# Two attention layers of a small transformer: keys of all tiles turned in one go, value blocks laid out ahead of the tiles

**Trace summary.** How to read it: one execution, slowest core, us unless ns; L and a number is a source line. 1 busy time by engine, 2 the same in 40 slices (tenths; PEclk the granted TensorE clock), 3 DMA queues, 4 the chain that set the end, 5 groups by cost and what they waited for, 6 DMA issues and landing times.

```text
span 522.8 us, 10709 instructions
## 1 busy us (share of the span) xinstructions
PE 423.5 (81%) x3374; PEld 317.2 (61%) x3375; DVE 297.3 (57%) x778; ACT 212.7 (41%) x525; POOL 198.0 (38%) x205
## 2 busy tenths in 40 slices
PE   0358677578899998459997999869999999998873
PEld 0136565257899987347875787536666566656662
DVE  4756776557566646846775106815554545543655
ACT  1246666231344422233552665525444444442221
POOL 4423636202544206761221110553333333204773
PEclk9998878778999989878998999969999999999987
DMA  8401133020344412247000689623333333312443
GB/s 286 101 1 54 64 119 118 0 82 0 83 121 120 101 61 71 66 154 300 0 1 2 181 306 309 219 71 92 104 106 101 101 110 101 100 50 82 130 130 92
DMA packets 29024, 56.08 MB, mean 107 GB/s; under 512 B 5398, under 2 KB 18926, under 8 KB 28998
## 3 DMA queue, kind: packets, MB, share of 16 engines
q1 hardware_dynamic: 23238, 40.00, 22.8%
q0 software_dynamic: 5760, 15.74, 11.5%
HBM read 43.13 MB, written 12.58 MB: 107 GB/s over the span
## 4 chain that ended last, share of the span: by engine, by line
PE 61%; DVE 11%; issue 10%; POOL 10%; DMA 4%; ACT 3%; SPq 0%; DVEq 0%; POOLq 0%; ACTq 0%
PE S L1613 7%; PE b L1569 7%; PE b L1624 6%; PE b L1632 5%; POOL got L594 5%; PE T L1619 3%; PE b L1606 2%; PE b L1392 2%; PE S L1366 2%; PE b L1416 2%; PE S L1416 2%; PE S L1418 2%; PE S L1417 2%; PE S L1585 2%; PE b L1417 2%
## 5 line engine op out<-in xcount | busy, mean ns | idle before, releaser
L584 POOL DMA_INDIRECT rin<-row_table,token_of x48 | 46.0, 958 | 68.6 <-PE b L1606 64.4
L594 POOL DMA_INDIRECT got<-sorted_y,slot x48 | 47.0, 979 | 53.6 <-DMA sorted_y<-ysb 21.3
L369 POOL TENSOR_TENSOR Kbd<-qk,consts_sb 128x1024 f32<-128x1024 f32 x14 | 26.5, 1892 | 60.1 <-ACT qk L658 60.0
L1237 DVE COPY hT<-T 88x256 f32<-88x256 f32 x48 | 20.2, 421 | 48.1 <-PE T L1619 48.1
L1613 PE MATMUL S<-Wf,rT 128*64 x192 | 40.7, 336 | 0.0
L1613 PE MATMUL S<-wG,rT 128*64 128x176 f32 x192 | 40.7, 336 | 0.0
L1569 PE MATMUL b<-rawx 128*128 128x176 f32 (+1 forms) x192 | 40.0, 345 | 0.6 <-ACT Asf L754 0.6
L1624 PEld LDWEIGHTS b<-hT,rdw 88*128 88x128 f32 x192 | 25.0, 190 | 18.1 <-DVE hT L1237 17.7
L1569 PEld LDWEIGHTS b<-rawx 128*128 128x128 f32 x192 | 29.6, 189 | 7.5 <-ACT Wf L760 3.8
L1624 PE MATMUL b<-hT,rdw 88*128 88x128 f32 x192 | 34.1, 300 | 0.0
L584 POOL DMA_INDIRECT r_in<-row_table,token_of x24 | 22.9, 955 | 26.5 <-PE b L1514 23.4
(11 more groups left out here) (271 smaller groups left out, 1174.0 us busy)
## 6 DMA issues: line engine op xcount, KB each, us to landing
rawx<-in_wexp SPq DMA_DIRECT2D x32, 496.0 KB, 5.2
sorted_y<-ysb SPq DMA_DIRECT2D x48, 128.0 KB, 1.7
raw<-in_w SPq DMA_DIRECT2D x8, 745.0 KB, 4.3
sorted_y<-r_y SPq DMA_DIRECT2D x24, 128.0 KB, 1.7
X<-in_x SPq DMA_DIRECT2D x1, 1024.0 KB, 7.3
row_table<-xn_all SPq DMA_DIRECT2D x1, 1024.0 KB, 4.5
row_table<-rows SPq DMA_DIRECT2D x1, 1024.0 KB, 7.7
out<-X SPq DMA_DIRECT2D x8, 128.0 KB, 1.9
```

Of the source, the lines that this page charges most:

```text
L369: return engine.tensor_tensor(Kbd[:, p, :].rearrange("p (b h k) -> p b h k", b=4, h=KG), qk[:, p, C:2 * C].rearrange("p (b k) -> p b k", b ...
L584: g.indirect_dma_start(dst[:, n % NIN, :], None, row_table[:, :], bass.IndirectOffsetOnAxis(ap=L.token_of[:, n:n + 1], axis=0)).then_inc(l ...
L594: g.indirect_dma_start(dst[:, t % NGOT, k * C:(k + 1) * C], None, sorted_y[0:L.NT * P, :], bass.IndirectOffsetOnAxis(ap=L.slot[:, k * T + ...
L1237: v.tensor_copy(hT[:, b, :], T2h[b][0:FB, 0:2 * P]).then_inc(RW["tHe"], 1)
```

**Old kernel.**

- time, median of 3 runs: 523.61 us (521.93 to 523.92)
- the profiled execution's own time: 524.88 us
- its span: 522.8 us
- TensorE matmul busy: 423.5 us (81%)
- TensorE weight load busy: 317.2 us (61%)
- VectorE busy: 297.3 us (57%)
- ScalarE busy: 212.7 us (41%)
- GpSimd busy: 198.0 us (38%)
- moved by DMA: 56.08 MB
- chain that ended last: PE 61%, VectorE 11%, issue 10%, GpSimd 10%, DMA 4%, ScalarE 3%

**Reference program.**

```python
x = x + tanh(g_xattn[0]) * L0_xattn(layernorm(x), ctx, ctx, ...)
x = x + tanh(g_ffn[0])   * L0_ffn(layernorm(x), ...)      # 8 experts, 2 for each token
x = x + tanh(g_xattn[1]) * L1_xattn(layernorm(x), ctx, ...)
x = x + tanh(g_ffn[1])   * L1_ffn(layernorm(x), ...)      # 32 experts, 4 for each token

def L0_xattn(q, k, v, ...):                 # ctx is 64 wide: 4 key/value heads, each serves 4 query heads
    q, k = rms_norm(q, q_norm_w), rms_norm(k, k_norm_w)
    q, k = rope(q), rope(k)
    ...
    scores = einsum('bgnqd,bgkd->bgnqk', qg, k) * scale     # causal, 64 keys
    out = einsum('bgnqk,bgkd->bgnqd', softmax(scores), v)
    return out @ w_out.T

def L1_xattn(q, latent_kv, Wq, Wkv_expand, Wout):           # 16 heads of 16
    qp = q @ Wq.T
    k, v = split(latent_kv @ Wkv_expand.T, 2)
    ...
    return out @ Wout.T
```

**Modification.**

- Keys: `kT` holds the turned keys of all 8 tiles. In layer 0 TensorE turns the 64 columns of rotated keys of all tiles (8 transposes into two banks), and four matmuls of 512 columns with a 0/1 matrix (`CO_REP`, 256 more columns of `consts`) repeat them for the heads. In layer 1 four matmuls of 512 columns make them from `ctx_t`. ScalarE evicts them. The per-tile widening `kx`, its two transposes and the per-tile key matmuls are gone, and `qs` (256 columns) takes the place of `qk` (512). `Kbd` now waits for `kT` and for the scores of two tiles before, no longer for the tile's own `qk`.
- Values: layer 0 reads the blocks for all tiles from memory (`vbd0`, 2.2 MB in two halves, where `ctx_dup` of 0.5 MB was read). Layer 1 reads the same array again as a frame for zeros and ones into `V1`, behind the stores of the first mixture's rows, computes the values of all tiles in one go ahead of its tiles, and ScalarE copies them in. The per-tile stages `v` of ScalarE, TensorE and VectorE and layer 1's `ctx` copies are gone, as are the memsets of `Vbd`.
- Orders: layer 0's TensorE has `qkT` first in an iteration, where it was last; ScalarE has `qk` first and `split` ahead of `exp`. The tile loops are now unrolled in full.

```diff
--- before.py
+++ after.py
@@ -71,10 +71,11 @@
 
 CO_ID, CO_MASK, CO_HM, CO_TRI, CO_ONE, CO_COS, CO_SIN, CO_IOTA, CO_TOK = 0, 128, 192, 200, 328, 456, 472, 488, 616
 CO_ID2 = CO_TOK + T
-NCONST = CO_ID2 + SEQ
+CO_REP = CO_ID2 + SEQ
+NCONST = CO_REP + C
 
 INPUTS = {
-    "x": (TOKENS, C), "ctx": (TOKENS, CKV), "ctx_t": (CKV, TOKENS), "ctx_dup": (P, 16 * CKV),
+    "x": (TOKENS, C), "ctx": (TOKENS, CKV), "ctx_t": (CKV, TOKENS), "vbd0": (P, T * 2 * NH * VW),
     "gates": (P, 4), "q_w": (P, C), "k_w": (P, CKV), "consts": (P, NCONST),
     "wo0": (P, 2 * C), "w0": (P, W0COLS), "wq1": (P, 2 * C), "wkv1": (CKV, 2 * C), "wo1": (P, 2 * C),
     "wr1": (P, 2 * WR1), "rd": (FB, 2 * R1), "s_rd": (FB, 4 * R1), "wexp": (E1, P, WEXP), "wsh": (P, WSH),
...
@@ -212,7 +212,7 @@
         ctxk = sb("ctxk", [P, T * CKV], stack=att0)
         ctxw = sb("ctxw", [P, T * CKV], stack=att0)
         ctxr = sb("ctxr", [P, T * CKV], stack=att0)
-        ctxd = sb("ctxd", [P, 16 * CKV], stack=att0)
+        V0 = sb("V0", [P, T * 2 * NH * VW], stack=att0)
         qw = sb("qw", [P, C], stack=att0)
         kw = sb("kw", [P, CKV], stack=att0)
         cosq = sb("cosq", [P, C], stack=att0)
...
@@ -280,6 +279,9 @@
         Msf = sb("Msf", [P, C])
         xT = sb("xT", [P, 2, C])
         xTs = sb("xTs", [P, T, C])
+        v1 = ExitStack()
+        V1 = sb("V1", [P, T * 2 * NH * VW], stack=v1)
+        v1.close()
         rows = sb("rows", [P, T * C])
...
@@ -317,7 +319,7 @@
 
 
 
-        LOADS = {"x": ("x",), "ctx": ("ctx",), "tables": ("consts", "k_w", "q_w"), "attn0": ("gates", "ctx_dup", "wo0"),
...
@@ -361,35 +364,32 @@
         st_y = [sem(f"st_y{n}") for n in range(NOUT)]
         ld_got = [sem(f"ld_got{n}") for n in range(NGOT)]
 
+        key_banks = ((S2h[0], S2h[1], T2h[0], T2h[1]), (b4[:], b5[:], b6[:], b7[:]))
+
         block = ctx.enter_context(nc.Block())
 
-        def block_keys(engine, p):
+        def block_keys(engine, t, p):
 
             shape = [P, 4, KG, SEQ]
             return engine.tensor_tensor(Kbd[:, p, :].rearrange("p (b h k) -> p b h k", b=4, h=KG),
-                                        qk[:, p, C:2 * C].rearrange("p (b k) -> p b k", b=4).unsqueeze(2).to_broadcast(shape),
+                                        kT[:, col(t, C)].rearrange("p (b k) -> p b k", b=4).unsqueeze(2).to_broadcast(shape),
                                         consts[:, CO_HM:CO_HM + KG].unsqueeze(1).unsqueeze(3).to_broadcast(shape), ALU.mult)
 
+        def keys_ready(engine, layer, t):
+
+            engine.wait_ge(AT["kTe"], 4 * layer + (2 if isinstance(t, int) and t < T // 2 else 4))
+
         def attention_order(eng, step, stages):
 
 
 
 
 
-            lags = [lag for _, lag in stages] + [-1, 3]
-            first, pairs = -min(lags), (T - max(lags) + min(lags)) // 2
-
-            def iteration(k, k2):
+            lags = [lag for _, lag in stages]
+            for k in range(-max(lags), T - min(lags)):
                 for stage, lag in stages:
-                    if not isinstance(k, int) or 0 <= k + lag < T:
-                        step(stage, k + lag, (k2 + lag) % 2)
-            for k in range(-max(lags), first):
-                iteration(k, k)
-            with eng.Fori(0, pairs) as i:
-                for q in range(2):
-                    iteration(i * 2 + first + q, first + q)
-            for k in range(first + 2 * pairs, T - min(lags)):
-                iteration(k, k)
+                    if 0 <= k + lag < T:
+                        step(stage, k + lag, (k + lag) % 2)
 
         def first_columns(L, engine, part):
 
...
@@ -427,7 +427,7 @@
         @block.sync
         def _(sp):
             for name, dst in (("ctx", ctxk), ("consts", consts), ("k_w", kw), ("q_w", qw), ("x", X), ("gates", gates),
-                              ("ctx_dup", ctxd), ("wo0", wo[0])):
+                              ("wo0", wo[0])):
                 src = a[name]
                 if name in ("x", "ctx"):
                     sp.dma_start(dst[:].rearrange("p (t c) -> p t c", t=T), src.rearrange("(t p) c -> p t c", p=P)
...
@@ -440,6 +440,9 @@
                     sp.wait_ge(AT["split_lo"], t - 1)
                     sp.wait_ge(AT["split_lo2"], t - 1)
                 sp.dma_start(raw0[:, t % 2, :], a["w0"][:, t * SPLIT:(t + 1) * SPLIT]).then_inc(ld_w0[t % 2], 16)
+                if t < 2:
+                    half = slice(t * T * NH * VW, (t + 1) * T * NH * VW)
+                    sp.dma_start(V0[:, half], a["vbd0"][:, half]).then_inc(ld_v[t], 16)
                 if t == 1:
                     for name, dst in (("ctx_t", ctxT), ("wq1", wq1), ("wkv1", wkv1), ("wo1", wo[1])):
                         sp.dma_start(dst[:], a[name]).then_inc(ld[lot[name]], 16)
@@ -458,6 +461,7 @@
             for n in range(NOUT):
                 sp.sem_inc(st_y[n], 16)
             rows_out(0, NT0, r0_y)
+            sp.dma_start(V1[:], a["vbd0"]).then_inc(ld_v[2], 16)
             sp.wait_ge(F["mix"], T * K0)
             for name, dst in (("wr1", wr1), ("wsh", wsh), ("rd", rdw), ("s_rd", srdw)):
                 sp.dma_start(dst[:], a[name]).then_inc(ld[lot[name]], 16)
@@ -484,14 +488,7 @@
...
@@ -542,8 +539,9 @@
                         if not isinstance(t, int) or t >= KBD_DVE:
                             if isinstance(t, int) and t == KBD_DVE:
                                 pool.wait_ge(s["kbd"], n)
-                            pool.wait_ge(s["qk"], n + 1)
-                            block_keys(g, p).then_inc(s["kbd"], 1)
+                            keys_ready(pool, layer, t)
+                            wait(pool, s["scores"], n - 1)
+                            block_keys(g, t, p).then_inc(s["kbd"], 1)
                         if layer == 0 and isinstance(t, int) and t == 0:
                             roots(0, (1,))
 
...
@@ -655,44 +653,46 @@
                     elif stage == "qk":
 
                         act.wait_ge(s["qkT"], n + 1)
-                        s_.activation(qk[:, p, :], b4[:], ACT.Copy, scale=1.0 if layer == 0 else QS ** 0.5
+                        s_.activation(qs[:, p, :], b4[:, 0:C], ACT.Copy, scale=1.0 if layer == 0 else QS ** 0.5
                                       ).then_inc(s["qk"], 1)
-                    elif stage == "kx":
-
-                        if isinstance(t, int) and t == 0:
-                            act.wait_ge(k_rot, 1)
-                        s_.activation(kx[:, p, :].rearrange("p (g r d) -> p g r d", g=NKV, d=HD),
-                                      ctxr[:, col(t, CKV)].rearrange("p (g d) -> p g d", d=HD).unsqueeze(2)
-                                      .to_broadcast([P, NKV, NH // NKV, HD]), ACT.Copy).then_inc(s["kx"], 1)
                     elif stage == "oT":
                         act.wait_ge(s["oT"], n + 1)
                         s_.activation(oT[:], b6[:, 0:C], ACT.Copy).then_inc(s["oTe"], 1)
-                    elif stage == "v":
-
-                        if isinstance(t, int) and t == 0:
-                            loaded(act, "attn0")
-                            act.wait_ge(setup, 6)
-                        for r in range(2):
-                            rows_ = slice(SEQ * r, SEQ * r + SEQ)
-                            dst = Vbd[rows_, p, :].rearrange("p (b u w) -> p b u w", b=8, u=2)[:, :, :, VW * r:VW * r + HD]
-                            src = ctxd[rows_, col(t, 2 * CKV)].rearrange("p (b d) -> p b d", d=HD)
-                            ins = s_.activation(dst, src.unsqueeze(2).to_broadcast([SEQ, 8, 2, HD]), ACT.Copy)
-                        ins.then_inc(s["v"], 1)
                     elif stage == "exp":
                         act.wait_ge(s["sub"], n + 1)
                         s_.activation(Ssb[:, p, :], Ssb[:, p, :], ACT.Exp).then_inc(s["exp"], 1)
-                    elif stage == "ctx":
-
-                        if isinstance(t, int) and t == 0:
-                            loaded(act, "attn1")
-                        wait(act, s["vT"], t - 1)
-                        s_.activation(cst[:, p, :], ctxT[:, col(t, P)], ACT.Copy).then_inc(s["ctx"], 1)
+                    elif stage == "v":
+
+                        if not isinstance(t, int) or t > 1:
+                            return
+                        if t == 0:
+                            act.wait_ge(ld_v[2], 16)
+                        act.wait_ge(s["vT"], t + 1)
+                        for r in range(2):
+                            rows_ = slice(SEQ * r, SEQ * r + SEQ)
+                            for u, src in ((0, T2[rows_, :]),) if t == 0 else ((4, b5[rows_, :]), (6, b7[rows_, :])):
+                                n_ = 4 if t == 0 else 2
+                                dst = V1[rows_, bass.ds(u * 2 * NH * VW, n_ * 2 * NH * VW)].rearrange(
+                                    "p (j w) -> p j w", w=2 * VW)[:, :, VW * r:VW * r + HD]
+                                ins = s_.activation(dst, src.rearrange("p (j d) -> p j d", d=HD), ACT.Copy)
+                        ins.then_inc(s["v"], 1)
```

(127 more changed lines are left out.)

1 line of the change is left out of this document (removed).

**Predicted.** Layer 0's attention was taken as bound by hand-overs in a loop, layer 1 by TensorE. Savings of 9 - 1.5 + 10, about 18 us, gave 505 us, range 495 to 514 us, with chance 0.94 for faster.

**Outcome.** Run time went down by 3.0%.

| | before | after |
|---|---|---|
| time, median | 523.76 us (4 runs) | 509.22 us (4 runs, 504.32 to 514.96) |
| ratio to before, 95% interval | | 0.9702, 0.961 to 0.9795 |
| the profiled execution's own time | 524.88 us | 509.55 us |
| its span | 522.8 us | 507.7 us |

A forecast was written before the change was run, and what follows sets the result against it.

The forecast's parts named there:

- a loop through the block-diagonal keys holds the tiles apart: Layer 0's attention: taking Kbd out of the loop cuts a tile from about 8 to 6.8 us, saving about 9 us.
- Turning the keys ahead costs 1.5 us at the start: Start of layer 0's attention: turning the keys ahead of the tiles adds about 1.5 us.
- 1.07 us out of each iteration: Layer 1's attention: values (0.43 us) and keys (0.64 us) leave each TensorE-bound iteration, 5 us over five full iterations.
- The block-diagonal keys of tile 1 can start 1.7 us sooner, with the gathers and additions behind them: Layer 1: Kbd of tile 1 no longer waits for its qk and starts about 1.7 us sooner, gathers and additions following.
- The value copies leave the start and the drain, 3 us: Layer 1's attention: value copies no longer stand in its start and drain, saving some 3 us more.
- Products ahead run mostly while TensorE would wait: Layer 1: the same key and value products run ahead, about 7 us, mostly while TensorE would wait for gathers.
- way to a slower kernel: Layer 1's read delays gathers 7 us, products ahead cost 7 us at low clock, layer 0's loop closes elsewhere: about 530 us.
- The 2.2 MB read holds up the gathers: Layer 1: the 2.2 MB read delays the gathers by its own 7 us, part of the strongest way to a slower kernel.

**Why the prediction was right.**

The forecast was 505 us and the median is 509.22 us, inside the range of 495 to 514 us, and faster as forecast. The main cause: in layer 0's attention a tile now follows the one before it after 6.43 us instead of 8.26 us, 11.0 us over six steps, and in layer 1's attention an iteration takes 5.58 us instead of 6.70, 5.6 us over five. With all of layer 0's old loop put back in the kernel after (wait, order of stages and work), tiles were 8.40 us apart again and layer 0's attention ended at 97.1 us instead of 87.1. That kernel took as long as the kernel before (ratio 1.001, 0.9966 to 1.0054), but not by layer 0 alone: layer 1's attention, unchanged, took 76.1 us in its profile instead of 66.6, at the low level of TensorE's clock.

That the sum came so near is in part luck. Two errors in layer 0 cancel, and the 10 us of layer 1 were reached in a profile that entered that layer at the high level of the clock.

- **Layer 0, "a loop through the block-diagonal keys holds the tiles apart": right, the term mis-sized.** The loop went from the evicted queries to `Kbd` on GpSimd, the sine product behind it, the queries' sum, the turned queries and back to their eviction. Forecast were 6.8 us a tile and 9 us over eight tiles. It was 6.43 us, and the gain of 1.83 us came in six steps, 10.96 us. The gain isn't the wait alone. With the wait of `Kbd` for the tile's evicted queries put back tiles were 7.45 us apart, and there VectorE didn't stand idle, its short operations took longer beside GpSimd. With wait and old order they were 7.25 us apart, with ScalarE's removed copies alone 6.53 us, and only with everything together 8.40 us. So the removed work counted only together with the wait: the copies (0.85 and 0.42 us in a tile) cost 0.10 us a tile by themselves, which is within the scatter of 6.43 to 6.63 us among kernels with the same layer 0. How much of the last step, 7.25 to 8.40 us, is the copies' and how much the two transposes' and the wider eviction's wasn't tried. What a tile waits for now is VectorE, busy 26.08 of 30 us where it had been busy 18.64.
- **"Turning the keys ahead costs 1.5 us at the start": wrong, half of what it was.** The second tile's scores started 2.99 us later (33.30 against 30.31 us), and the tail from the last scores to the end of the attention grew by another 0.93 us. The prediction gave no working for the 1.5 us. TensorE had stood idle until then, and the rows of the kernel after show 1.89 us for eight transposes and 7.3 us for four key products of 512 columns, 1.8 us each, where the same-sized products of layer 1 took 0.92 us each. These are durations of the low level, though the granted clock reads 1.00 in that stretch. The two errors in layer 0 have opposite signs, so its sum was near: 7.5 us forecast, 7.0 us measured.
- **Layer 1, "1.07 us out of each iteration": right.** The iterations went from 6.70 to 5.58 us. With the values computed tile by tile again they took 6.01 us, and the 0.43 us of the value products stood in the chain.
- **"The block-diagonal keys of tile 1 can start 1.7 us sooner, with the gathers and additions behind them": right.** They started 6.8 us after the first mixture of experts ended, before the change 8.6 us. GpSimd's first weighting of a gathered row started 13.96 us after it instead of 15.51 us: 1.6 us.
- **"The value copies leave the start and the drain, 3 us": about right.** The scores of tile 2 came 3.87 us sooner, of which 1.6 us are the gathers' and 2.3 us are left. With the values computed and copied tile by tile again these scores came 2.4 us later, and the rest of the stage lost 1.0 us beyond five times 0.43 us; products and copies weren't tried apart. All in all layer 1 gave 9.65 us where 10 were forecast.
- **"Products ahead run mostly while TensorE would wait": right only at the high level of the clock.** They stand in front of the first turned x, which ran 7.4 us after the stage began instead of 0.5 us, and VectorE waits for it before it goes on with the second layer norm and the additions. The products took 7.5 us at a granted clock of 1.00 and 14.5 us at 0.50, and VectorE stood 2.66 us for that x in the first case and 9.20 us in a profile of the second. In four profiles with this same layer 1 and the low level there, its attention took 75.7 to 76.1 us instead of 66.6, no better than the 76.2 us of before. The iterations were as short as in the kernel after; the lead-in ate the gain. The kernel before entered the stage at 1.00 in its one profile, so what it takes at the low level isn't known. The prediction had the low level only as part of its way to a slower kernel, at 7 us. With the value products moved behind the first scores the stage took 70.6 us at the low level; the clock came back earlier there, which is a part of that.
- **"The 2.2 MB read holds up the gathers": not what happened.** It was the prediction's way to a slower kernel. The read landed 8.5 us after its issue at 189.9 us, under the last tiles of the first mixture of experts, and a gather took 2.8 us in the median from issue to landing in both traces.
- **What nobody forecast: 2.85 us lost in the first mixture of experts,** whose code is the same. Some 1.5 us lie between its first and fourth addition into `X`, 9.21 us instead of 7.68. The granted clock was 0.50 from 123.3 to 126.7 us there, and products of 352 columns followed one another by 0.29 us until they reached 0.16. The low level fell on this place in three of the eight profiles, which took 9.2 us, and in none of the five that took 7.7 us. The other 1.1 us lie ahead of the first addition (36.00 us instead of 34.88). The granted clock of the first 24 us was 0.57 instead of 0.71, but that doesn't explain them: with ScalarE's removed copies put back it was 0.54, and the first addition came after 34.64 us. What does stays open. All eight profiles have the same code in this stage and took 112.5 to 116.9 us for it. So the 2.85 us can't be put down to the change. They are two thirds of the distance between 505 and 509.2 us in this profile; the four runs after spread over 504.3 to 515.0 us.

The rows behind the last point and behind TensorE's idle start. In the first three the columns are window and length, then busy us of PE, PEld, DVE, ACT and POOL, granted clock, DMA share and GB/s.

Kernel before, 24 us of the first mixture of experts:

```profile
96.20:120.00 23.80, 16.43 (x80) 10.76 (x81) 13.17 (x83) 6.48 (x14) 0.00 (x0) 0.71 0.14 45
```

Kernel after, the same stretch:

```profile
89.20:113.20 24.00, 18.05 (x77) 11.78 (x77) 12.63 (x81) 6.58 (x14) 0.00 (x0) 0.57 0.13 45
```

Kernel after with ScalarE's removed copies put back, its first 24 us of the stage:

```profile
88.24:112.24 24.00, 17.34 (x60) 11.17 (x60) 12.14 (x78) 6.59 (x14) 1.39 (x3) 0.54 0.13 45
```

Kernel after, timeline rows of its start:

```profile
15.35 1.89 PE L1394 MATMUL b<-consts_sb,ctxr 128*64 128x128 f32 x8 [15.35 <-DVE ctxr L892]
...
17.17 3.78 PE L1406 MATMUL S<-Ssb,consts_sb 64*128 64x512 f32 x4
...
20.75 3.61 PE L1406 MATMUL T<-Ssb,consts_sb 64*128 64x512 f32 x4
```

The first of the timeline rows has 15.35 us of idle time in front of it, and each pair of key products behind it takes 3.6 to 3.8 us.

**What to carry to other kernels.**

Where no engine is full, look for the loop in the trace. In the kernel before it showed as 3.98 us of idle time before a sum of 0.42 us. The sum waited for a product on GpSimd that stood behind `Kbd`, and `Kbd` had waited 5.96 us for an eviction whose result it needed only in part. Judge work that left an engine together with the loop it stood in: 1.27 us of ScalarE's copies cost 0.10 us a tile when put back alone. A part of such a change put back alone shows only a part of it (7.45 us for the wait, 7.25 us for wait and order), and the whole shows with everything back (8.40 us). Work gathered into a block ahead of a pipeline costs what TensorE's clock is at that place, 7.5 or 14.5 us here. Look first whether another engine waits for what comes behind the block. Put behind the first scores, the value products left layer 1 at 70.6 us at the low level instead of 76, though the times of the launches didn't separate the two kernels.

**What the runs showed of the hardware.**

**TensorE stayed at the low level while it was full.** In the kernel after with ScalarE's removed copies put back, the granted clock was 0.50 at the start of layer 1's attention, from 201.97 us on, with TensorE busy 6.00 of 6.00 us in the stretch from 206 us. It was 0.50 over the following stretch too, busy 5.53 of 6.00 us. In the kernel after it was 1.00 in the stretch from 204.01 to 208 us, with the same products. By the Trainium skill's page "TensorE: Matmul & The Clock Gate", section "What's actually happening", the low level is the default and activity releases it, and the table there has these two levels. The trace agrees on the two levels: the same key products took 0.92 and 1.79 us. It shows no release in these two stretches, busy as they were, and there the measurement decides.

**Two short operations of VectorE took four to five times as long beside GpSimd.** The scaling of x took 1.98 us instead of 0.41 and the product with the cosines 1.91 us instead of 0.42, while GpSimd multiplied `Kbd` and split weights, in the kernel where `Kbd` alone waited again for the evicted queries. Moving that operation of GpSimd by one wait brought about 3 us into an iteration in this way. Each of the two ended 0.15 to 0.3 us behind the GpSimd operation beside it (50.49 against 50.34 us, 52.43 against 52.14 us), so their length is what was left of that operation and no factor of their own. By the Trainium skill's "GPSIMD Engine Reference", section "1. Specifications", GpSimd shares its SBUF interfaces with VectorE, with contention for VectorE's instructions that have two SBUF inputs or run in a 2-port mode. The trace agrees so far as it shows: both lengthened operations read SBUF alone. An operation that reads PSUM, the maximum of the scores, took 1.21 us in the kernel after with GpSimd's `Kbd` beside it from its first third on, and 1.21 to 1.22 us in layer 1 before, with GpSimd idle or issuing gathers.
